# First attention of a two-sequence hybrid block: transposes in halves of 64 rows over shared pairs of banks

## The chip, the cores and the metric

One Trainium2 chip, all eight cores. Each core works on two of the sixteen sequences, with its own copy of the weights, and no core waits for another. The metric is the device time of the slowest core in microseconds.

## The reference

The input x is 16 sequences of 512 tokens with 128 features. Four layers follow one another, each with a layer norm in front and a residual:

```python
x = x + attn_a(_layernorm(x))   # 16 heads of 64, causal
x = x + ffn(_layernorm(x))      # 8 experts, the best 2 of each token
x = x + attn_b(_layernorm(x))   # 16 heads of 8, scores times a decay by distance
x = x + ffn(_layernorm(x))      # the same experts once more
```

The first attention, the one that is changed, computes

```python
q = (x @ Wq).reshape(B, S, H, dk); k = (x @ Wk)...; v = (x @ Wv)...
scores = jnp.einsum('bqhd,bkhd->bhqk', q / math.sqrt(dk), k)
scores = scores + jnp.where(causal, 0.0, -jnp.inf)
attn = jax.nn.softmax(scores, axis=-1)
out = jnp.einsum('bhqk,bkhd->bqhd', attn, v).reshape(B, S, H * dv)
return x + out @ Wo
```

(the inner residual adds the normalised x).

## The kernel before

A core's two sequences are two lanes. Each lane goes through the same list of numbered slots: the head of the first attention, its 64 units (16 heads of 4 tiles of 128 queries), a tail with the first experts, then the same for the second attention. `run` writes this order out by hand for every engine: slot after slot, in each slot lane 0 and then lane 1, which is 4 slots (OFFSET, one head) behind. In the slots in which both lanes are in their units, PE and VectorE have orders of their own (`both_a`), which take a step of both lanes together. There is no queue and no planner; an engine works through its list and waits on semaphores. A "step" below is one slot t of this stage, counted modulo 16; lane 0 is at its unit n = t, lane 1 at n = t - 4. Because 4 is one head, both lanes are at the same query tile i = t mod 4, with 128 (i + 1) columns of keys, and at heads of different parity: the 64 features of one lane's head lie in rows 0 to 63, those of the other's in rows 64 to 127.

A unit passes through the engines over several steps:

- step n, PE: scores of unit n (`scores_a`, L1120), three matmuls of 64 rows for the rounded and remaining parts of queries and keys, both lanes' alternating; VectorE: mask and row maximum (`mask_and_maximum`, L829) from the PSUM bank into `probs_a`;
- step n + 1, ScalarE: exponential with the row sum (`step_a`, L555);
- step n + 2, VectorE: reciprocal of the row sum (L818); GpSimd: normalisation (L419);
- step n + 3, PE: transposes of the unit's i + 1 blocks of 128x128 (`turn_a`, L1135);
- step n + 4, ScalarE: copy of the turned blocks from PSUM to `probs_t` (`step_a`, L547).

Behind the transposes of a step PE does the rest (`rest_a`): every fourth step (0, 4, 8, 12) the projection of the next pair's queries or keys of both lanes (P, L992 to L994, 512 columns; ScalarE rounds it, L526, VectorE splits off the remainder, L696); in steps 10 and 11 for lane 0 and 14 and 15 for lane 1 the values of four heads (V, L992 to L994, 256 columns); in steps 6 and 14 for lane 0 and 2 and 10 for lane 1 the products of a pair of heads' probabilities and values (PV, L1100, tiles of 64 columns).

Each lane has three banks R for scores and turned blocks, used in rotation, and one bank O for all else:

```python
def scores_bank(l, n):
    return R[l][2 * n % len(R[l])]
def turned_bank(l, stage, m):
    return R[l][(2 * (m + LAG[stage]) + 1) % len(R[l])]
```

So the transposes of a step go into the bank in which the scores of the step before lay, and wait for that lane's maximum (`max_ready`); the scores of a step go into the bank of the transposes of two steps before, and wait for ScalarE's copy (`pta_ready`). The functions that the change touches follow, and what calls them.

## Time and profile before

| | us |
|---|---|
| median of 3 runs (lowest, highest) | 422.05 (421.52, 422.06) |
| the profiled execution: its time, its span on the slowest core | 422.35, 420.3 |
| spans of the eight cores | 416.6 to 420.3 |
| PE busy in the span | 380.1 (90%) |
| ScalarE (ACT) busy | 266.6 (63%) |
| VectorE (DVE) busy | 249.4 (59%) |
| GpSimd (POOL) busy | 194.2 (46%) |
| the chain of work that ended last: share of PE | 72% |
| of it the transposes of the first attention (L1135), its scores (L1120) | 8%, 7% |

Busy shares are means over stages that have different limits. The first attention's units run from about 25 to 194 us. Matmuls are pipelined and the trace models their ends, so PE counts as busy while one matmul drains; "PEld" rows are the weight loads, which overlap matmuls and whose starts are the better clock of PE's progress. "issue" after an idle time means that the profile shows nothing that the engine waited for. Times in rows are microseconds from the span's start.

### The profile page before, as it was taken

The page shows a single profiled execution, that of the slowest core. Times are in us where ns is not written, and L with a number is a line of the kernel's source. Part 1 is how long each engine was busy: PE and PEld are TensorE (multiplying, and loading weights), DVE is VectorE, ACT ScalarE, POOL GpSimd, SP SyncE. Part 2 cuts the span into 40 slices and gives each one's busy share as a digit, 9 for nine tenths or more (in the row PEclk, how much of TensorE's full clock was granted, in tenths as well). Part 3 has the DMA queues.
Part 4 walks back from the last instruction along what each step waited for, and adds up shares of the span by engine and source line. Part 5 has one row for each costly group of instructions (what it writes and reads, how often), then busy time and mean ns, then how long its engine had stood idle before and what let it go on. Part 6 is the DMA issues. An engine that isn't in the chain of part 4 may idle for free.

```text
span 420.3 us, 9034 instructions; the slowest of 8 cores (416.6 to 420.3 us)
## 1 busy us (share of the span) xinstructions
PE 380.1 (90%) x2868; PEld 283.0 (67%) x2868; DVE 249.4 (59%) x985; ACT 266.6 (63%) x692; POOL 194.2 (46%) x315
## 2 busy tenths in 40 slices
PE   1499998999999999999899748999999999996996
PEld 1366765666666666567888635877877877864885
DVE  1876744544554455420367767876776877734684
ACT  1268987988888888873127422765675665662264
POOL 1623433333343334431000439999798797740000
PEclk9999999999999999999999996999999999998699
DMA  6710000000000000000000037212000000000001
GB/s 161 216 41 2 0 2 1 2 2 0 2 2 1 3 2 0 2 2 0 2 2 0 1 84 165 55 46 56 2 3 2 1 3 1 2 2 2 1 2 50
DMA packets 10990, 9.68 MB, mean 23 GB/s; under 512 B 2336, under 2 KB 8384, under 8 KB 10944
## 3 DMA queue, kind: packets, MB, share of 16 engines
q1 hardware_dynamic: 9600, 8.25, 8.1%
q10 hardware_dynamic: 1344, 0.85, 0.8%
q8 instruction: 24, 0.39, 0.4%
q14 instruction: 22, 0.18, 0.1%
HBM read 4.38 MB, written 0.52 MB: 12 GB/s over the span
## 4 chain that ended last, share of the span: by engine, by line
PE 72%; DVE 8%; issue 8%; ACT 6%; POOL 3%; DMA 2%; SPq 0%; DVEq 0%; POOLq 0%; ACTq 0%
PE R L1214 13%; PE R L1135 8%; PE O L1100 8%; PE R L1203 7%; PE R L1120 7%; PE O L1178 7%; PE O L992 3%; ACT units L555 3%; PE O L1165 3%; PE O L993 2%; PE O L994 2%; DMA tokens<-in 2%; PE O L1030 2%; PE R L992 2%; DVE tokens L716 2%
## 5 line engine op out<-in xcount | busy, mean ns | idle before, releaser
L419 POOL TENSOR_SCALAR units<-units,inverse_sum 128x128 f32<-128x128 f32 (+3 forms) x128 | 66.4, 532 | 105.2 <-DVE inverse_sum L818 104.7
L582 ACT ACTIVATE probs_t<-R 128x512 f32<-128x512 f32 x128 | 75.4, 600 | 52.1 <-PE R L1214 46.5
L901 DVE CUSTOM_DVE_ANT_0 units<-R,decay 128x512 f32<-128x512 f32 x128 | 85.6, 690 | 34.9 <-issue 29.8
L829 DVE CUSTOM_DVE_ANT_0 units<-R,causal 128x128 f32<-128x128 f32 (+3 forms) x128 | 57.9, 485 | 70.2 <-issue 43.4
L428 POOL TENSOR_SCALAR units<-units,max_b 128x512 f32<-128x512 f32 x128 | 87.2, 698 | 16.5 <-DVE max_b L901 16.2
L1214 PE MATMUL R<-ident,units 128*128 128x128 f32 x512 | 77.6, 275 | 1.9 <-DVE max_b L901 1.4
L555 ACT ACTIVATE units<-units,neg_max 128x128 f32<-128x128 f32 (+3 forms) x128 | 73.5, 574 | 5.3 <-DVE neg_max L829 5.2
L1214 PEld LDWEIGHTS R<-ident,units 128*128 128x128 f32 x512 | 63.1, 142 | 12.6 <-issue 4.4
L1203 PE MATMUL R<-k_pad,parts 128*128 128x512 f32 x128 | 62.2, 493 | 4.4 <-POOL k_pad L409 4.3
L547 ACT ACTIVATE probs_t<-R 128x128 f32<-128x128 f32 (+3 forms) x128 | 56.2, 444 | 4.1 <-PE R L1135 4.1
L1135 PE MATMUL R<-ident,units 128*128 128x128 f32 x320 | 50.7, 284 | 3.3 <-DVE neg_max L829 2.1
L1120 PE MATMUL R<-k_pad,parts 64*128 64x384 f32 (+3 forms) x384 | 49.6, 350 | 1.7 <-ACT probs_t L547 1.6
L1135 PEld LDWEIGHTS R<-ident,units 128*128 128x128 f32 x320 | 33.9, 141 | 19.1 <-issue 13.1
L1120 PEld LDWEIGHTS R<-k_pad,parts 64*128 64x128 f32 x384 | 30.8, 187 | 16.7 <-issue 13.1
L384 POOL TENSOR_TENSOR rstd<-var_eps,minus_half 128x4 f32<-128x4 f32 x8 | 8.2, 1026 | 68.4 <-DVE var_eps L710 68.4
L1100 PE MATMUL O<-probs_t,tokens 128*64 128x512 f32 (+3 forms) x256 | 38.0, 439 | 0.0
L1203 PEld LDWEIGHTS R<-k_pad,parts 128*128 128x128 f32 x128 | 24.8, 197 | 10.7 <-issue 9.8
L1178 PE MATMUL O<-probs_t,heads_a 128*32 128x256 f32 x512 | 30.9, 382 | 0.0
L1100 PEld LDWEIGHTS O<-probs_t,tokens 128*64 128x64 f32 x256 | 17.0, 136 | 19.6 <-issue 16.7
L555 ACT ACTIVATION_READ_ACCUMULATOR units<-units,neg_max 128x1 f32 x128 | 26.9, 210 | 0.0
L409 POOL TENSOR_SCALAR k_pad<-parts,head_rows 128x512 fp32r<-128x512 f32 x32 | 22.2, 695 | 6.4 <-DMA parts<-heads_a 6.4
L1178 PEld LDWEIGHTS O<-probs_t,heads_a 128*32 128x32 f32 x512 | 15.0, 109 | 10.9 <-issue 2.7
(135 smaller groups left out, 547.5 us busy)
## 6 DMA issues: line engine op xcount, KB each, us to landing
parts<-heads_a SPq DMA_DIRECT2D x32, 128.0 KB, 2.4
heads_a<-in SPq DMA_DIRECT2D x2, 512.0 KB, 9.5
tokens<-in SPq DMA_DIRECT2D x2, 256.0 KB, 7.0
probs_t<-in ACTq DMA_DIRECT2D x2, 256.0 KB, 6.7
probs_t<-in SPq DMA_DIRECT2D x2, 256.0 KB, 9.3
wo_sb<-in SPq DMA_DIRECT2D x1, 512.0 KB, 12.2
out<-tokens SPq DMA_DIRECT2D x4, 128.0 KB, 1.9
decay<-in SPq DMA_DIRECT2D x1, 448.0 KB, 6.6
```

What stands on the lines that cost most here:

```text
L419: nc.gpsimd.tensor_scalar(probs_a[l][:, m % P_SLOTS[A], 0:cols], probs_a[l][:, m % P_SLOTS[A], 0:cols], inverse_sum[l][:, m:m + 1], 1.0, A ...
L428: nc.gpsimd.tensor_scalar(logits_b[l][:, m % P_SLOTS[B], :], logits_b[l][:, m % P_SLOTS[B], :], -1.0, max_b[l][:, m:m + 1], ALU.mult, ALU. ...
L555: nc.scalar.activation(probs_a[l][:, e % P_SLOTS[A], 0:cols], probs_a[l][:, e % P_SLOTS[A], 0:cols], ACT.Exp, scale=-1.0, bias=neg_max[l][ ...
L582: nc.scalar.activation(probs_tb[l][:, t // 2 % PT_SLOTS_B, :, P * (i % 2):P * (i % 2) + P], turned_bank(l, B, t)[:, :].rearrange("p (j q) ...
L829: nc.vector.tensor_tensor_reduce(out=probs_a[l][:, n % P_SLOTS[A], 0:cols], in0=scores_bank(l, n)[:, 0:cols], in1=causal[:, SEQ - cols:SEQ ...
L901: nc.vector.tensor_tensor_reduce(out=logits_b[l][:, e % P_SLOTS[B], :], in0=scores_bank(l, e)[:, :], in1=decay[:, first:first + SEQ], scal ...
L1100: mm = nc.tensor.matmul(O[l][DK * hh:DK * hh + DK, P * j:SEQ], v_a[l][:, j, DK * (h % V_HEADS):DK * (h % V_HEADS) + DK], probs_t[l][:, h % ...
L1120: mm = nc.tensor.matmul(scores_bank(l, n)[:, 0:cols], q[rows, slot, queries], k[rows, slot, 0:cols], start=(which == 0), stop=(which == 2))
L1135: mm = nc.tensor.transpose(turned_bank(l, A, m)[:, P * j:P * j + P], probs_a[l][:, m % P_SLOTS[A], P * j:P * j + P], ident[:, :])
L1178: mm = nc.tensor.matmul(O[l][ROW * hh:ROW * hh + ROW, HALF * half:HALF * half + HALF], v_b[l][:, j, QUAD * g + hh:QUAD * g + hh + 2, :].re ...
L1203: nc.tensor.matmul(scores_bank(l, n)[:, :], q_stack[l][:, g, P * i:P * i + P], k_pad[l][:, (QUAD * g + hh) % K_SLOTS, :], start=True, stop ...
L1214: mm = nc.tensor.transpose(turned_bank(l, B, m)[:, P * j:P * j + P], logits_b[l][:, m % P_SLOTS[B], P * j:P * j + P], ident[:, :])
```

## The change

The six banks R become three pairs (`duo`), pair n holding bank n of both lanes. The scores of both lanes of a step lie in one pair, as before each in its lane's bank. A transpose is cut into two halves of 64 rows: each half loads 64 rows and 128 columns of the probabilities, moves 64 columns of the identity, and writes to the bank of its own, rows 0 to 63 to the pair's first bank and rows 64 to 127 to its second. Both lanes' turned blocks share the pair, lane 0 in columns 0 to 255 of both banks and lane 1 in columns 256 to 511. So the waits follow slots and not units: the first transposes of a step wait for both lanes' maxima of the step before, and ScalarE's copy of either lane waits until both lanes are turned. The copy reads both banks in runs of 64. ScalarE gets an order of its own for steps of both lanes: the two copies first, then lane 0's exponential and its rounding of parts, values and pairs, then lane 1's. Two waits are new elsewhere: the first scores wait for all of the split fused weights, and lane 0's first experts for lane 1's last copy.

```diff
+HALF_P = P // 2
...
-        R = [[pb(f"R{l}{n}") for n in range(3)] for l in LANES]
+        duo = [ctx.enter_context(nc.psum_tensor(f"R{n}", [P, 2, SEQ], f32)) for n in range(3)]
+        R = [[t[:, l, :] for t in duo] for l in LANES]
...
-        def scores_bank(l, n):
-            return R[l][2 * n % len(R[l])]
+        def scores_bank(l, stage, n):
+            at = n + OFFSET * l if stage == A else n
+            return R[l][2 * at % len(R[l])]
...
+        def turned_halves(l, m, blocks):
+            at = m + LAG[A] + OFFSET * l
+            return duo[(2 * at + 1) % len(duo)][:, :, HALF * l:HALF * l + HALF_P * blocks]
+        def scored_before(l, at):
+            return min(max(at - OFFSET * l, 0), UNITS)
+        def turned_before(l, at):
+            return min(max(at - OFFSET * l - LAG[A], 0), UNITS)
...
-            def step_a(l, n):
...
+            def copy_turned(l, n, other):
                 t = n - LAG[A] - 1
                 if 0 <= t < UNITS:
                     h, i = unit_a(t)
                     act.wait_ge(ta_done[l], t + 1)
+                    if 0 <= other - LAG[A] - 1 < UNITS:
+                        act.wait_ge(ta_done[1 - l], other - LAG[A])
...
-                    nc.scalar.activation(probs_t[l][:, h % PT_SLOTS_A, 0:i + 1, P * i:P * i + P],
-                                         turned_bank(l, A, t)[:, 0:P * (i + 1)].rearrange("p (j q) -> p j q", q=P), ACT.Copy).then_inc(pta_ready[l], 1)
+                    nc.scalar.activation(probs_t[l][:, h % PT_SLOTS_A, 0:i + 1, P * i:P * i + P].rearrange("p j (a c) -> p a j c", a=2),
+                                         turned_halves(l, t, i + 1).rearrange("p a (j c) -> p a j c", c=HALF_P), ACT.Copy).then_inc(pta_ready[l], 1)
...
+            def both_a(n):
+                for l in LANES:
+                    copy_turned(l, n[l], n[1 - l])
+                for l in LANES:
+                    rest_a(l, n[l])
...
             def expert_half(l, stage, n):
+                if (l, stage, n) == (0, A, 0):
+                    pe.wait_ge(pta_ready[1], UNITS)
...
             def scores_a(units):
...
-                    if n >= LAG[A] + 2:
-                        pe.wait_ge(pta_ready[l], n - LAG[A] - 1)
-                    elif n >= len(R[l]):
-                        pe.wait_ge(max_ready[l], n - len(R[l]) + 1)
+                    if n == 0:
+                        pe.wait_ge(fused_split, FUSED_GROUPS)
+                    at = n + OFFSET * l
+                    turned = [turned_before(x, at - 1) for x in LANES]
+                    if turned[0] == 0:
+                        if n >= len(duo):
+                            pe.wait_ge(max_ready[l], n - len(duo) + 1)
+                    else:
+                        for x in LANES:
+                            if turned[x] and (len(units) == 1 or x == l):
+                                pe.wait_ge(pta_ready[x], turned[x])
...
-            def turn_a(l, n):
+            def turn_a(l, n, at, others):
                 m = n - LAG[A]
...
-                    if n - 1 < UNITS:
-                        pe.wait_ge(max_ready[l], n)
-                    else:
-                        pe.wait_ge(pta_ready[l], m - len(R[l]) + 1)
-                    for j in range(i + 1):
-                        mm = nc.tensor.transpose(turned_bank(l, A, m)[:, P * j:P * j + P], probs_a[l][:, m % P_SLOTS[A], P * j:P * j + P], ident[:, :])
-                    mm.then_inc(ta_done[l], 1)
+                for x in others:
+                    if scored_before(x, at) > scored_before(x, at - 1):
+                        pe.wait_ge(max_ready[x], scored_before(x, at))
+                    elif turned_before(x, at - 2):
+                        pe.wait_ge(pta_ready[x], turned_before(x, at - 2))
+                to, of = turned_halves(l, m, i + 1), probs_a[l][:, m % P_SLOTS[A], :]
+                for j in range(i + 1):
+                    for half in range(2):
+                        rows = slice(HALF_P * half, HALF_P * half + HALF_P)
+                        mm = nc.tensor.transpose(to[:, half, HALF_P * j:HALF_P * j + HALF_P], of[rows, P * j:P * j + P], ident[rows, rows])
+                mm.then_inc(ta_done[l], 1)
+            def turn_lanes(n, at):
+                first = True
+                for l in sorted(n):
+                    if 0 <= n[l] - LAG[A] < UNITS:
+                        turn_a(l, n[l], at, LANES if first else [])
+                        first = False
...
             def both_a(n):
                 scores_a([(l, n[l]) for l in LANES if n[l] < UNITS])
-                for l in LANES:
-                    turn_a(l, n[l])
+                turn_lanes(dict(enumerate(n)), n[0])
```

## Rows read from the trace of the kernel before

**Rows 1.** Slowest core: span in us and mean granted TensorE clock.
```profile
core 0: 420.3 us, clock 0.974
```

**Rows 2.** Busy time of each engine by stretch of the span, with the granted clock.
```profile
core 0: us, PE busy (x) PEld busy (x) DVE busy (x) ACT busy (x) POOL busy (x), PEclk, DMA share, GB/s
...
100.70:142.50 41.80, 40.80 (x289) 26.89 (x288) 21.32 (x105) 36.57 (x113) 16.57 (x32) 1.00 0.01 2
244.80:251.80 7.00, 2.85 (x12) 1.70 (x12) 4.21 (x8) 1.37 (x2) 0.67 (x2) 1.00 0.51 115
251.80:258.60 6.80, 5.44 (x16) 3.69 (x17) 3.88 (x12) 1.19 (x2) 6.13 (x11) 0.50 0.79 179
```

**Rows 3.** Groups by line: busy us, mean ns; idle before, releaser.
```profile
L547 ACT ACTIVATE probs_t<-R 128x128 f32<-128x128 f32 (+3 forms) x128 | 56.2, 444 | 4.1 <-PE R L1135 4.1
L1135 PE MATMUL R<-ident,units 128*128 128x128 f32 x320 | 50.7, 284 | 3.3 <-DVE neg_max L829 2.1 <-POOL units L419 1.0
...
L1135 PEld LDWEIGHTS R<-ident,units 128*128 128x128 f32 x320 | 33.9, 141 | 19.1 <-issue 13.1 <-POOL units L419 3.2
```

**Rows 4.** Weight loads in order of time: start us, us from first to last.
```profile
98.37 0.53 PEld L1120 LDWEIGHTS R<-k_pad,parts 64*128 64x128 f32 x6
...
101.58 0.19 PEld L992 LDWEIGHTS O<-parts,wqk_hi 128*128 128x128 f32 x1
...
103.43 0.41 PEld L1120 LDWEIGHTS R<-k_pad,parts 64*128 64x128 f32 x6 [0.37 <-issue]
...
105.50 0.86 PEld L1135 LDWEIGHTS R<-ident,units 128*128 128x128 f32 x8 [0.25 <-issue]
106.53 0.20 PEld L1100 LDWEIGHTS O<-probs_t,tokens 128*64 128x64 f32 x4 [0.17 <-issue]
...
108.83 0.53 PEld L1120 LDWEIGHTS R<-k_pad,parts 64*128 64x128 f32 x6 [0.17 <-issue]
...
113.16 0.42 PEld L1120 LDWEIGHTS R<-k_pad,parts 64*128 64x128 f32 x6 [0.37 <-issue]
...
118.57 0.53 PEld L1120 LDWEIGHTS R<-k_pad,parts 64*128 64x128 f32 x6 [0.17 <-issue]
...
121.13 0.20 PEld L1135 LDWEIGHTS R<-ident,units 128*128 128x128 f32 x2 [0.41 <-issue]
121.30 0.19 PEld L992 LDWEIGHTS O<-parts,wqk_hi 128*128 128x128 f32 x1
...
122.89 0.41 PEld L1120 LDWEIGHTS R<-k_pad,parts 64*128 64x128 f32 x6 [0.36 <-issue]
...
125.79 0.19 PEld L992 LDWEIGHTS O<-wv_hi,parts 128*128 128x128 f32 x1
...
126.69 0.20 PEld L1100 LDWEIGHTS O<-probs_t,tokens 128*64 128x64 f32 x4
...
129.00 0.53 PEld L1120 LDWEIGHTS R<-k_pad,parts 64*128 64x128 f32 x6 [0.17 <-issue]
...
133.88 0.42 PEld L1120 LDWEIGHTS R<-k_pad,parts 64*128 64x128 f32 x6 [0.37 <-issue]
...
140.18 0.53 PEld L1120 LDWEIGHTS R<-k_pad,parts 64*128 64x128 f32 x6
```

**Rows 5.** VectorE in order of time: ends of maxima, splits of parts.
```profile
120.93 0.08 DVE L829 DVE_READ_ACCUMULATOR2_ANT neg_max<- 128x1 f32 x1
...
124.37 0.08 DVE L829 DVE_READ_ACCUMULATOR2_ANT neg_max<- 128x1 f32 x1
...
124.97 0.68 DVE L696 TENSOR_TENSOR k_pad<-O,k_pad 128x512 fp32r<-128x512 f32 x1
```

**Rows 6.** Matmuls in order of time: scores, then projections.
```profile
108.83 0.96 PE L1120 MATMUL R<-k_pad,parts 64*128 64x512 f32 x6
...
111.90 0.40 PE L993 MATMUL O<-parts,wqk_hi 128*128 128x512 f32 x1
112.14 0.40 PE L994 MATMUL O<-parts,wqk_lo 128*128 128x512 f32 x1
```

More of the change, by code:

```diff
@@ L283, in product_bank, with turned_bank @@
             return R[l][n % len(R[l])]
-        def scores_bank(l, n):
-            return R[l][2 * n % len(R[l])]
-        def turned_bank(l, stage, m):
-            return R[l][(2 * (m + LAG[stage]) + 1) % len(R[l])]
+        def scores_bank(l, stage, n):
+            at = n + OFFSET * l if stage == A else n
+            return R[l][2 * at % len(R[l])]
+        def turned_bank(l, m):
+            return R[l][(2 * (m + LAG[B]) + 1) % len(R[l])]
+        def turned_halves(l, m, blocks):
[5 more added lines that the diff above has]
+            return min(max(at - OFFSET * l - LAG[A], 0), UNITS)
         def run(head_a, unit_a, tail_a, head_b, unit_b, tail_b, both_a=None):
@@ L563, in step_a @@
                     keep_pair(l, n // (2 * TILES) - 1)
+            def step_a(l, n):
+                copy_turned(l, n, n + OFFSET * (l or -1))
+                rest_a(l, n)
+            def both_a(n):
[3 more added lines that the diff above has]
+                    rest_a(l, n[l])
             def keep_quad(l, g):
@@ L661, in tail_b @@
                 mixture(l, B, k)
-            run(head_a, step_a, tail_a, head_b, step_b, tail_b)
+            run(head_a, step_a, tail_a, head_b, step_b, tail_b, both_a)
         @block.vector
@@ L900, in step_b @@
                     first = P * (TILES - 1 - i)
-                    nc.vector.tensor_tensor_reduce(out=logits_b[l][:, e % P_SLOTS[B], :], in0=scores_bank(l, e)[:, :], in1=decay[:, first:first + SEQ],
+                    nc.vector.tensor_tensor_reduce(out=logits_b[l][:, e % P_SLOTS[B], :], in0=scores_bank(l, B, e)[:, :], in1=decay[:, first:first + SEQ],
                                                    scale=1.0, scalar=-3e38, op0=ALU.mult, op1=ALU.max,
@@ L1119, in scores_a @@
                         q, k = (q_lo if which == 2 else q_hi)[l], (k_lo if which == 1 else k_hi)[l]
-                        mm = nc.tensor.matmul(scores_bank(l, n)[:, 0:cols], q[rows, slot, queries], k[rows, slot, 0:cols], start=(which == 0), stop=(which == 2))
+                        mm = nc.tensor.matmul(scores_bank(l, A, n)[:, 0:cols], q[rows, slot, queries], k[rows, slot, 0:cols], start=(which == 0), stop=(which == 2))
                         if which == 2:
                             mm.then_inc(sa_done[l], 1)
-            def turn_a(l, n):
+            def turn_a(l, n, at, others):
                 m = n - LAG[A]
-                if 0 <= m < UNITS:
-                    i = unit_a(m)[1]
-                    pe.wait_ge(norm_ready[l], m + 1)
-                    if n - 1 < UNITS:
-                        pe.wait_ge(max_ready[l], n)
-                    else:
-                        pe.wait_ge(pta_ready[l], m - len(R[l]) + 1)
-                    for j in range(i + 1):
-                        mm = nc.tensor.transpose(turned_bank(l, A, m)[:, P * j:P * j + P], probs_a[l][:, m % P_SLOTS[A], P * j:P * j + P], ident[:, :])
-                    mm.then_inc(ta_done[l], 1)
+                i = unit_a(m)[1]
+                pe.wait_ge(norm_ready[l], m + 1)
+                for x in others:
[15 more added lines that the diff above has]
+                        first = False
             def rest_a(l, n):
@@ L1148, in step_a @@
                 scores_a([(l, n)] if n < UNITS else [])
-                turn_a(l, n)
+                turn_lanes({l: n}, n + OFFSET * l)
                 rest_a(l, n)
@@ L1202, in step_b @@
                         pe.wait_ge(decayed[l], n - len(R[l]) + 1)
-                    nc.tensor.matmul(scores_bank(l, n)[:, :], q_stack[l][:, g, P * i:P * i + P], k_pad[l][:, (QUAD * g + hh) % K_SLOTS, :],
+                    nc.tensor.matmul(scores_bank(l, B, n)[:, :], q_stack[l][:, g, P * i:P * i + P], k_pad[l][:, (QUAD * g + hh) % K_SLOTS, :],
                                      start=True, stop=True).then_inc(sb_done[l], 1)
@@ L1213, in step_b @@
                     for j in range(TILES):
-                        mm = nc.tensor.transpose(turned_bank(l, B, m)[:, P * j:P * j + P], logits_b[l][:, m % P_SLOTS[B], P * j:P * j + P], ident[:, :])
+                        mm = nc.tensor.transpose(turned_bank(l, m)[:, P * j:P * j + P], logits_b[l][:, m % P_SLOTS[B], P * j:P * j + P], ident[:, :])
                     mm.then_inc(tb_done[l], 1)
```

11 lines of the change are left out of this document (6 added, 5 removed).

## The prediction

> **What bounds the kernel now.** I read the cores first [rows 1]: the slowest core's span is 420.3 us and the execution took 422.35 us, 1.7 us outside the span and 0.3 us above the median of the three runs shown, 422.05. Then the stage that the change touches, in one stretch of 16 steps in the middle of the first attention [rows 2]: PE is busy 40.80 us of 41.80, ScalarE 36.57, VectorE 21.32, GpSimd 16.57, and the granted clock is 1.00. So PE sets the pace, and ScalarE has 5.2 us of air in 41.8. The groups of instructions [rows 3] say what of it the change touches: 320 transposes of 128x128 blocks on PE, 50.7 us of busy time, and ScalarE's 128 copies of them.
>
> The weight loads in order of time [rows 4] show how PE spends it. Steps come in pairs. An odd step has hardly any work behind its transposes (at most the values of one lane); an even step has projections (P) or the products of probabilities and values (PV). The first load of the scores of the odd steps falls at 98.37, 103.43, 108.83, 113.16, 118.57, 122.89, 129.00, 133.88 and 140.18 us: pairs of 5.06, 5.40, 4.33, 5.41, 4.32, 6.11, 4.88 and 6.30 us, 41.81 together. I predict these eight numbers anew.
>
> Two more things are to be seen there. Where the kind of tile changes, the next load waits: the last of eight transposes' loads starts 0.86 - 0.14 = 0.72 us after 105.50, and the next load, of a 64-column tile, comes at 106.53, 0.31 us on, where the next load of the same kind would come after about 0.11 us. Scores to transposes and back are two such joints in each step. And at step 8 of the sixteen (118.57) PE does not wait for itself: its second pair of transposes starts at 121.13, 0.12 us after VectorE's second maximum ended (120.93 + 0.08) [rows 5], and that is 2.56 us after the scores of the step before began.
>
> **The transposes.** Each block becomes two halves, so 320 pairs of load and matmul become 640. Eight blocks' loads span 0.72 us in seven gaps; two blocks' loads start 0.20 - 0.14 = 0.06 us apart [rows 4]. So a load takes 0.057 us when it is first, and in the steady state a block takes (0.72 - 0.06)/6 = 0.11 us: what sets the pace is the matmul with 128 moving columns, not the load. A half moves 64 columns, 0.055 us by that. Whether the two halves of a block run side by side the trace of before does not show for transposes; the score matmuls, which also sit in 64-row tiles of two banks, do: six of 512 columns take 0.96 us, where unpaired matmuls of 512 columns start 0.24 us apart [rows 6], which would be 5 x 0.24 + 0.40 = 1.6 us. So the bounds of a block are 0.057 us (side by side, then the load sets it) and 0.11 us (one after the other, no gain). The nearest row is the scores', same tile height and two banks, so I take 0.057.
>
> A rule speaks against it. The Trainium skill, page "TensorE: Matmul & The Clock Gate", section "LDWEIGHTS (loading the stationary operand)", has a load take its columns divided by 1.2 ns, whatever the rows; a half still loads 128 columns, so a block would stay at 107 ns and the time would be the second rival's. The scores' loads agree with it (six in 0.41 us, three pairs 0.11 us apart), the transposes' loads at 0.06 us do not.
>
> **The joints.** Scores and transposes now share the 64-row tile, so the joint between them should go, and the one from transposes to the next scores in odd steps; instead every even step has a joint between transposes and P or V. Its length is 0.31 us less the 0.055 us by which the last matmul is shorter: 0.255 us.
>
> **The new wait.** Both lanes' turned blocks share a pair of banks, in which both lanes' scores of the step before lay. So the first transposes now wait for the maxima of both lanes; before, lane 0's went ahead while VectorE worked on lane 1. Behind that wait on PE stand both lanes' transposes and the P or PV of the step. From the first load of the odd step's scores to the even step's transposes this chain takes, with 512 columns, the 2.56 us above; with 256 columns the second maximum ends at 124.37 + 0.08, plus 0.12, less 122.89: 1.68 us [rows 4, 5]. PE's own way there is now shorter: with 512 columns some 0.6 us of scores, two pairs of halves at 0.06 and three short score pairs at 0.11, 1.0 us; with 256 columns 103.43 to 105.50 less one joint and six times 0.05 us, 1.5 us [rows 4]. So VectorE's chain is what ends last in every pair, and most of what PE saves turns into this wait.
>
> **The sum, pair by pair.** Transposes to the next kind of load: two blocks a lane 3 x 0.057 + 0.255 = 0.43 us; four blocks a lane 7 x 0.057 + 0.255 = 0.65. Work behind: P of both lanes 122.89 - 121.30 = 1.59 us, with its wait for the values' copy 103.43 - 101.58 = 1.85; PV 108.83 - 106.53 = 2.30; V 126.69 - 125.79 = 0.90 [rows 4]. Steps 15 to 1: 2.56 + 0.43 + 1.85 = 4.84. Steps 1 to 3: lane 1's PV needs the split of its part, and the two splits end at 124.97 + 0.68 = 125.65, 1.08 us after the moment 124.57 at which the transposes could start [rows 5], 1.17 with the signal: 1.68 + 1.17 + 2.30 = 5.15. Steps 3 to 5: 2.56 + 0.43 + 1.59 = 4.58. Steps 5 to 7: 1.68 + 0.65 + 2.30 = 4.63. Steps 7 to 9: 4.58. Steps 9 to 11: 1.68 + 0.65 + 0.90 + 2.30 = 5.53. Steps 11 to 13: 4.58 without a wait for the values' copy, 4.88 as now with it; I take 4.73. Steps 13 to 15: 5.53. Together 39.57 us, 2.24 less than 41.81. The odd steps' own V lies inside the 2.56 us.
>
> The stage has 64 steps of both or one lane; the first five and the last ones wait for other things, so I count 3.5 such stretches: 3.5 x 2.24 = 7.8 us. 422.35 - 7.8 = 414.5 in the profiled execution's terms, 414.3 against the median. Without the halves' own gain, the share of the joints is nearly nothing, since it vanishes in VectorE's chain.
>
> **What costs nothing.** ScalarE's copies stay 128 of the same sizes, 444 ns in the mean [rows 3]; the source lies in two banks and the runs are 64 long instead of 128. No row shows runs of 64; the four existing forms, one to four runs of 128, are the nearest, and put no price on a run; even 0.1 us a copy would be 16 x 2 x 0.1 = 3.2 us in a stretch, against ScalarE's air of 39.57 - 36.57 = 3.0 us, so what shows is between nothing and some 0.7 us in all. I take nothing. Copying both lanes first makes the second lane's copy earlier and its exponential no later than the maximum allows: nothing, 0.2 us either way a stretch. The wait of the first scores for all split weights and that of lane 0's experts for lane 1's last copy come after other waits that end later: nothing.
>
> **Rivals.** (1) PE's saving is not eaten: then a stretch falls until ScalarE is full, 36.57 us, and the time by 3.5 x 5.24 = 18 us, to 404. Against it stands the chain of 2.56 us, which is VectorE's and not changed. (2) The halves run one after the other or the loads set 0.11 us: short transposes 3 x 0.11 + 0.31 = 0.64 us, long 1.08; the pairs grow by 4 x 0.21 + 3 x 0.43 = 2.1 us a stretch (the pair 1 to 3 hides it under the split), the gain is 0.1 us, and the time 421.7. (3) Slower: the halves don't overlap and, the kinds of number differing (scores rounded, probabilities plain), the joint between scores and transposes stays too. Then the coupling alone is left: in the pairs with 256 columns PE's own way to the transposes stays 105.50 - 103.43 = 2.07 us instead of 1.68 [rows 4], in four pairs 1.6 us more, while P follows two short blocks without a joint, 4 x 0.2 less: about 0.8 us a stretch over rival 2, 2.8 us in all, 424.5. It decides from the point where a block takes 0.11 us and the joint 0.3. (4) The clock: with PE waiting 2.56 - 1.0 = some 1.5 us in half of the pairs the granted clock may fall to the lower of its two levels (1.00 is 2.4 GHz, 0.50 is 1.2), as it did at 251.8 us after 7 us in which PE was busy for 2.85 [rows 2]; a stretch as that one's 6.8 us would cost up to half its length, 3.4 us, and three of them bring the time above that of before. Against it: behind each of these waits stand 2 to 3 us of unbroken work, P or PV.
>
> **Numbers.** The forecast, 412.5 to 417: 0.68. Between it and no gain (a block of 0.07 to 0.1 us): 0.09. Rival 1, or part of it: 0.06. Rival 2: 0.08, three quarters of it within 0.2%, which is about what a measurement of this kernel can tell from no change. Rival 3: 0.06. Rival 4: 0.03. So faster 0.85, same 0.06, slower 0.09. The range 411 to 420.5 takes in the forecast, most of the cases between, and a part of rival 1.
>
> **What would show it.** Right: loads of the halves in pairs a few ns apart, pairs 0.06 us apart; transposes of even steps starting 0.12 us after the second lane's maximum, with PE idle before them; pairs of steps of 4.6, 5.15 and 5.5 us; ScalarE busy about 36.6 of 39.6 us. Wrong: loads of halves 0.05 us or more apart within a pair, a joint of 0.3 us ahead of the transposes, a clock below 1.00 before 190 us, or copies longer than now.

## The result, and the profile after

The changed kernel takes 414.62 us (median; 413.62 to 415.08) against 422.06 for the kernel before, run on the same chip: a ratio of 0.9826, 95% interval 0.9803 to 0.9849, or 7.4 us less. The forecast was 414.3, in a range of 411.0 to 420.5. The profiled execution took 414.96 us; its slowest core is number 6. In a few executions of these kernels the cores of a whole die ran at a lower clock and took longer; the medians hold them, the ratios leave them out.

The cores' view of the changed kernel, and then its windows, over the middle stretch from the first load of the scores of one step 15 to the next; the columns are those of [rows 1] and [rows 2].

```profile
core 6: 412.9 us, clock 0.970
```

```profile
95.21:135.14 39.93, 35.94 (x369) 25.06 (x368) 21.45 (x104) 36.97 (x113) 16.56 (x32) 1.00 0.01 2
```

The stretch took 41.81 us before and takes 39.93 now. PE was busy for 40.80 of it [rows 2], and is for 35.94: it shed 4.9 us of work and the stretch only 1.9, so 4.0 us of idle time stand where 1.0 stood. ScalarE's busy time has hardly moved (36.57 to 36.97), and the clock is at its higher level throughout. In the groups of instructions, the lines that answer to [rows 3]:

```profile
L563 ACT ACTIVATE probs_t<-R 128x128 f32<-128x128 f32 (+3 forms) x128 | 49.3, 444 | 4.3 <-PE R L1180 4.1
L1180 PE MATMUL R<-ident,units 64*128 64x64 f32 x640 | 33.7, 227 | 12.7 <-DVE neg_max L860 10.0 <-POOL units L435 0.9
```

There are 640 transposes for 320, with 33.7 us of busy time for 50.7, and the copies still take 444 ns in the mean: runs of 64 elements instead of 128, from two banks, put nothing on them. The last columns say where much of the saving went: PE now waits 10.0 us in all for VectorE's maxima (2.1 before). The weight loads in order of time, for comparison with [rows 4]:

```profile
95.21 0.53 PEld L1161 LDWEIGHTS R<-k_pad,parts 64*128 64x128 f32 x6
...
97.13 0.41 PEld L1161 LDWEIGHTS R<-k_pad,parts 64*128 64x128 f32 x6
97.78 0.35 PEld L1180 LDWEIGHTS R<-ident,units 64*128 64x128 f32 x8 [0.24 <-issue]
98.20 0.19 PEld L1023 LDWEIGHTS O<-parts,wqk_hi 128*128 128x128 f32 x1
...
98.54 0.19 PEld L1025 LDWEIGHTS O<-parts,wqk_lo 128*128 128x128 f32 x1
99.20 0.19 PEld L1023 LDWEIGHTS O<-parts,wqk_hi 128*128 128x128 f32 x1 [0.47 <-issue]
...
100.10 0.42 PEld L1161 LDWEIGHTS R<-k_pad,parts 64*128 64x128 f32 x6 [0.37 <-issue]
...
100.87 0.49 PEld L1161 LDWEIGHTS R<-k_pad,parts 64*128 64x128 f32 x6
101.79 0.60 PEld L1180 LDWEIGHTS R<-ident,units 64*128 64x128 f32 x16 [0.44 <-issue]
...
105.30 0.53 PEld L1161 LDWEIGHTS R<-k_pad,parts 64*128 64x128 f32 x6 [0.17 <-issue]
105.89 0.38 PEld L1180 LDWEIGHTS R<-ident,units 64*128 64x128 f32 x4
106.18 0.42 PEld L1161 LDWEIGHTS R<-k_pad,parts 64*128 64x128 f32 x6
107.88 0.35 PEld L1180 LDWEIGHTS R<-ident,units 64*128 64x128 f32 x8 [1.28 <-issue]
108.30 0.18 PEld L1023 LDWEIGHTS O<-parts,wqk_hi 128*128 128x128 f32 x1
```

Three readings. The halves: 16 loads of an even step in 0.60 us, (0.60 - 0.14)/15 = 0.031 us from one to the next (0.14 us is the last load itself), so a block takes 0.061 us where it took 0.11. The joint: the scores that follow an odd step's transposes do so without the 0.3 us of before; those at 106.18 come 0.05 us after the last of the four loads (105.89 + 0.38 - 0.14 = 106.13). The new wait: at 107.88 PE has loaded nothing for 1.28 us, and VectorE in order of time shows what ended that wait (it answers to [rows 5]):

```profile
107.07 0.08 DVE L860 DVE_READ_ACCUMULATOR2_ANT neg_max<- 128x1 f32 x1
...
107.68 0.08 DVE L860 DVE_READ_ACCUMULATOR2_ANT neg_max<- 128x1 f32 x1
```

The second lane's maximum ends at 107.76, and the transposes start 0.12 us later, 2.58 us after the scores at 105.30 began. The waits of PE between 50 and 180 us name the same one first (columns: total, times, longest):

```profile
PE R L1180 <- DVE neg_max L860: 8.0, 12, 1.2
```

Between the first loads of the scores of the odd steps the eight pairs of the stretch took, in us:

| pair of steps | 15 to 1 | 1 to 3 | 3 to 5 | 5 to 7 | 7 to 9 | 9 to 11 | 11 to 13 | 13 to 15 | sum |
|---|---|---|---|---|---|---|---|---|---|
| before | 5.05 | 5.40 | 4.33 | 5.41 | 4.32 | 6.11 | 4.88 | 6.31 | 41.81 |
| forecast | 4.84 | 5.15 | 4.58 | 4.63 | 4.58 | 5.53 | 4.73 | 5.53 | 39.57 |
| after | 4.88 | 5.20 | 4.59 | 4.67 | 4.58 | 5.57 | 4.87 | 5.57 | 39.93 |

### The profile page after: what moved, and what is told of

Read it like the earlier page. It is cut to its first block, busy times and chain, and to the rows that moved or that the text cites. A ratio compares the mean times of both kernels' runs of the same rounds, so it can differ in the third digit from the quotient of the medians.

```text
span 412.9 us, 9712 instructions; the slowest of 8 cores (409.3 to 412.9 us)
## 1 busy us (share of the span) xinstructions
PE 361.5 (88%) x3188; PEld 276.5 (67%) x3188; DVE 250.3 (61%) x985; ACT 267.2 (65%) x692; POOL 194.2 (47%) x315
## 4 chain that ended last, share of the span: by engine, by line
PE 71%; issue 10%; DVE 9%; ACT 5%; DMA 3%; POOL 2%; SPq 0%; DVEq 0%; ACTq 0%; POOLq 0%
PE R L1266 14%; PE R L1255 8%; PE O L1230 7%; PE O L1133 6%; PE R L1161 6%; PE R L1180 5%; PE O L1023 5%; PE O L1024 3%; PE O L1025 3%; PE O L1217 3%; DMA tokens<-in 3%; ACT units L576 2%; PE O L1063 2%; PE R L1023 2%; DVE tokens L747 2%
## 5 line engine op out<-in xcount | busy, mean ns | idle before, releaser
L1266 PE MATMUL R<-ident,units 128*128 128x128 f32 x512 | 78.0, 276 | 1.9 <-DVE max_b L932 1.8
L1266 PEld LDWEIGHTS R<-ident,units 128*128 128x128 f32 x512 | 63.5, 142 | 12.5 <-issue 5.0
L563 ACT ACTIVATE probs_t<-R 128x128 f32<-128x128 f32 (+3 forms) x128 | 49.3, 444 | 4.3 <-PE R L1180 4.1
L1161 PE MATMUL R<-k_pad,parts 64*128 64x384 f32 (+3 forms) x384 | 48.6, 347 | 0.6 <-ACT probs_t L563 0.5
L1180 PE MATMUL R<-ident,units 64*128 64x64 f32 x640 | 33.7, 227 | 12.7 <-DVE neg_max L860 10.0
L1180 PEld LDWEIGHTS R<-ident,units 64*128 64x128 f32 x640 | 28.5, 138 | 21.9 <-issue 15.3
## 6 DMA issues: line engine op xcount, KB each, us to landing
probs_t<-in SPq DMA_DIRECT2D x2, 256.0 KB, 10.2
```

The costliest lines, as they stand in the source:

```text
L1161: mm = nc.tensor.matmul(scores_bank(l, A, n)[:, 0:cols], q[rows, slot, queries], k[rows, slot, 0:cols], start=(which == 0), stop=(which == 2))
L1180: mm = nc.tensor.transpose(to[:, half, HALF_P * j:HALF_P * j + HALF_P], of[rows, P * j:P * j + P], ident[rows, rows])
L1266: mm = nc.tensor.transpose(turned_bank(l, m)[:, P * j:P * j + P], logits_b[l][:, m % P_SLOTS[B], P * j:P * j + P], ident[:, :])
```

## The experiments

The measure below is the time, and beside it the length of the three whole stretches of 16 steps (from the first load of the scores of step 15, 31 and 47 to that of 31, 47 and 63), on a core whose granted clock is 1.00 there. These lengths agree between such cores of one run within 0.1 us, which is finer than the ratios' intervals. They leave out the opening steps, in which the clock falls on some cores of every kernel here, before too.

| kernel | time, us | ratio to before, 95% interval | three stretches, us | their sum |
|---|---|---|---|---|
| before | 422.06 | | 43.04, 41.81, 39.99 | 124.84 |
| ScalarE's order alone | 419.97 | 0.9940 (0.9921 to 0.9959) | 41.68, 41.65, 39.31 | 122.64 |
| order and coupling, whole transposes | 421.65 | 0.9985 (0.9969 to 1.0002) | 42.07, 42.09, 39.73 | 123.89 |
| the change | 414.62 | 0.9826 (0.9803 to 0.9849) | 40.18, 39.93, 37.76 | 117.87 |
| the change with ScalarE's old order | 416.54 | 0.9862 (0.9843 to 0.9881) | 41.06, 40.08, 38.46 | 119.60 |
| halves by rows | 415.07 | 0.9831 (0.9809 to 0.9853) | 40.23, 39.99, 37.85 | 118.07 |
| both halves from the lower rows | 425.98 | 1.0099 (1.0067 to 1.0131) | 41.87, 41.82, 39.68 | 123.37 |
| every half twice | 422.58 | 1.0005 (0.9986 to 1.0024) | 41.95, 41.93, 39.77 | 123.65 |
| the change, maximum delayed | 421.19 | 0.9981 (0.9964 to 0.9998) | 41.55, 41.23, 39.41 | 122.19 |
| before, maximum delayed | 424.44 | 1.0052 (1.0035 to 1.0068) | 43.53, 42.24, 40.39 | 126.16 |
| projections first | 416.48 | 0.9863 (0.9844 to 0.9881) | 40.95, 39.63, 37.13 | 117.71 |
| exponentials last | 412.26 | 0.9775 (0.9751 to 0.9799) | 39.30, 39.27, 37.71 | 116.28 |
| both orders | 409.21 | 0.9686 (0.9662 to 0.9709) | 38.37, 37.02, 35.89 | 111.28 |
| both orders, from step 16 | 408.26 | 0.9656 (0.9642 to 0.9670) | 38.40, 37.03, 35.90 | 111.33 |

**ScalarE's order alone.** The kernel before, with ScalarE taking both lanes' copies first.

```diff
+            def both_a(n):
+                for l in LANES:
+                    copy_turned(l, n[l])
+                for l in LANES:
+                    rest_a(l, n[l])
...
-            run(head_a, step_a, tail_a, head_b, step_b, tail_b)
+            run(head_a, step_a, tail_a, head_b, step_b, tail_b, both_a)
```

> The kernel before with ScalarE's new order alone (both copies, then lane 0's exponential and the rest, then lane 1's); its banks, whole transposes and waits by lane stay. Theory: 421.5 to 422.3 us, no change that can be measured. Rival: the order alone gains 1 to 3 us, 419 to 421 us, most of it in the stretch in which ScalarE prepares the decay (steps 20 to 24).

It is 2.2 us faster: the rival held. The stretches say where: 1.36 us in the first, 0.16 in the second, 0.68 in the third. In the first, behind step 20, ScalarE computes the decay table of the second attention. ScalarE's rows of the kernel before (core 0) and then of this one (core 5), in order of time:

```profile
68.36 1.05 ACT L539 ACTIVATE decay<-decay,neg_alpha 128x896 f32<-128x896 f32 x1 [1.84 <-DVE neg_alpha L684]
69.31 0.26 ACT L547 ACTIVATE probs_t<-R 128x128 f32<-128x128 f32 x1
...
70.17 0.26 ACT L547 ACTIVATE probs_t<-R 128x128 f32<-128x128 f32 x1
```

```profile
66.05 0.45 ACT L544 ACTIVATE probs_t<-R 128x128 f32<-128x128 f32 x2 [0.56 <-PE R L1147]
67.33 1.05 ACT L550 ACTIVATE decay<-decay,neg_alpha 128x896 f32<-128x896 f32 x1 [0.84 <-DVE neg_alpha L696]
```

Before, ScalarE waits 1.84 us for the decay's input, computes it, and only then makes the two copies for which PE's next scores wait (at 70.55, after 0.76 us of idle time). With the copies first, they are made 1.3 us ahead of the decay, and the pair of steps from 19 to 21 takes 4.34 us instead of 4.75, the next 5.40 instead of 6.19.

**Order and coupling without the halves.** The changed kernel with whole 128-row transposes in the lane's own bank; the waits for both lanes and ScalarE's order stay. ScalarE's copy, left out below, reads the one bank in runs of 128 again.

```diff
-            return duo[(2 * at + 1) % len(duo)][:, :, HALF * l:HALF * l + HALF_P * blocks]
+            return duo[(2 * at + 1) % len(duo)][:, l, 0:P * blocks]
...
-                    for half in range(2):
-                        rows = slice(HALF_P * half, HALF_P * half + HALF_P)
-                        mm = nc.tensor.transpose(to[:, half, HALF_P * j:HALF_P * j + HALF_P], of[rows, P * j:P * j + P], ident[rows, rows])
+                    mm = nc.tensor.transpose(to[:, P * j:P * j + P], of[:, P * j:P * j + P], ident[:, :])
```

> The changed kernel with whole transposes of 128 rows, each lane's into a bank of its own as before; the waits for both lanes' maxima and turned blocks and ScalarE's new order stay. Theory, that the new wait costs 0.7 to 0.8 us a stretch of 16 steps and the halves and the joints more than pay for it: 424 to 425 us, slower than the kernel before by 0.5 to 0.7%, with joints of 0.26 to 0.55 us back between scores and transposes. Rival, that the wait costs nothing and the whole gain is the halves': 422 us within 0.4. Third: ScalarE's order gives the gain, then 415 to 418.

421.65 us: the coupling is not free, but the expectation had left out that the order pays for it. Against the order alone the coupling costs 1.7 us, 0.4 us in each stretch. In the middle one that is the pairs 3 to 5 and 7 to 9, 4.54 us each for 4.34 and 4.33, where the transposes now start 2.56 us after the scores of the step before, and not 1.96; in the other six pairs nothing.

**The change with ScalarE's old order.** The three waits and the halves stay; ScalarE again takes lane 0's whole step, then lane 1's.

```diff
             def both_a(n):
                 for l in LANES:
                     copy_turned(l, n[l], n[1 - l])
-                for l in LANES:
                     rest_a(l, n[l])
```

> The changed kernel with ScalarE's old order within a step (lane 0's copy, exponential and the rest, then lane 1's). Theory of the prediction, that the order is worth next to nothing, 0.2 us a stretch at most: 414.6 to 415.5 us. Rival, raised by the run with the coupling alone, which was 3 us faster than expected: the order is worth 2 to 3 us, 416.5 to 418 us, with ScalarE waiting for lane 1's transposes behind lane 0's work.

1.9 us slower than the change, 1.7 in the three stretches: the rival held. Taken from either side, then, the order is worth 1.7 to 2.2 us of the 7.4, and the halves with the coupling that they need are worth the rest: 122.64 - 117.87 = 4.8 us in three stretches.

**Halves by rows.** First the lower halves of all blocks of a lane, then the upper ones.

```diff
-                for j in range(i + 1):
-                    for half in range(2):
+                for half in range(2):
+                    for j in range(i + 1):
```

> The changed kernel with one edit: of a unit's halves all lower ones go first, then all upper ones, so that neighbours sit in the same 64 rows; loads, matmuls, banks, waits and tile kind are the same. Theory, that a half gains because its neighbour in the other rows runs beside it: a half then takes 0.055 us, a block 0.11, and the time goes to 420 to 422 us, the second rival's. Rival, that halves run one after the other and are merely short (0.03 us each, as the changed kernel's loads are spaced): nothing changes, 414.6 us within 0.5, and the loads stay 0.03 us apart.

No difference that the runs can tell: the theory's 420 to 422 us did not come. Neighbours in the program's order now sit in the same rows, and PE still starts eight loads in 0.36 us (this kernel's core 3; the same row of the change has 0.35):

```profile
97.68 0.36 PEld L1180 LDWEIGHTS R<-ident,units 64*128 64x128 f32 x8 [0.24 <-issue]
```

The starts are no longer even, though: in the second half of a 16-load row they come in pairs 1 to 7 ns apart and 0.06 us from pair to pair, as if each tile took its own halves in turn. So this order did not put the two tiles' halves one after the other, and the run tells nothing on what happens if they are. The next one does.

**Both halves from the lower rows.** Each block's two halves both load rows 0 to 63, so that all transposes use one and the same 64-row tile.

```diff
-                        rows = slice(HALF_P * half, HALF_P * half + HALF_P)
+                        rows = slice(0, HALF_P)
```

> The changed kernel in which both halves of a block load rows 0 to 63, so that all transposes of the stage sit in one and the same 64-row tile (the upper 64 queries of a tile get the lower ones' probabilities; the rest, the number of instructions, banks and waits are unchanged). Theory of the prediction, two tiles side by side: a half takes 0.055 us alone, a block 0.11, loads 0.055 us apart, 420 to 422 us. Rival, raised by the run with halves by rows: a half of 64 columns takes 0.03 us whatever ran before it; loads stay 0.03 us apart and the time 414.6 us within 0.6.

The row of the same step (core 1):

```profile
99.03 0.57 PEld L1180 LDWEIGHTS R<-ident,units 64*128 64x128 f32 x8
```

(0.57 - 0.14)/7 = 0.061 us from half to half, twice the 0.030 of the change, and the stretches are within 0.3 us of those with whole transposes. This shows that without two tiles at work at once nothing is left of the halves' gain. Page "TensorEngine Tiling (Array Packing)" of the Trainium skill, section "Key Properties", has different tiles carry out loads and matmuls in parallel, and the trace agrees. By its stretches alone the kernel would be 5.5 us slower than the change, at 420.1; its 425.98 lies outside the expectation and above the time of before. What the traces show beside it is the clock: on six of the cores it fell to 0.50 after 34 us, on core 1 for 10.2 us:

```profile
150.00:161.00 11.00, 8.95 (x87) 6.67 (x87) 6.29 (x33) 9.82 (x31) 4.12 (x8) 1.00 0.01 1
162.00:172.00 10.00, 10.00 (x55) 7.23 (x55) 2.69 (x13) 6.38 (x20) 3.25 (x7) 0.50 0.01 2
```

The same work that other cores do in 39.68 us takes this core 44.24 in the third stretch.

**Every half twice.** Each half's load and matmul issued two times, so the tile kinds and their joints are those of the change and a block takes about as long as before, 0.12 us for 0.11.

```diff
+                        for again in range(2):
+                            mm = nc.tensor.transpose(to[:, half, HALF_P * j:HALF_P * j + HALF_P], of[rows, P * j:P * j + P], ident[rows, rows])
```

> The changed kernel with each half issued twice, to the same place: the joints are those of the changed kernel, a block takes twice its 0.061 us, as long as the whole block of before or a little longer. Theory: the joints' own share is nearly nothing because it vanishes in VectorE's chain; transposes of even steps grow by 0.24 and 0.49 us, 2.4 to 2.9 us a stretch, and the time goes to 421.5 to 424.5 us. Rival, that the joints carry a good part of the gain: 417 to 420 us.

422.58 us, within the expectation, and the stretches are those of the whole transposes (123.65 against 123.89). But the pairs of steps show that this is two effects that cancel. First the whole transposes (core 5), then the halves twice (core 3), in the pair 5 to 7:

```profile
112.34 0.42 PEld L1161 LDWEIGHTS R<-k_pad,parts 64*128 64x128 f32 x6 [0.37 <-issue]
...
114.42 0.86 PEld L1178 LDWEIGHTS R<-ident,units 128*128 128x128 f32 x8 [0.25 <-issue]
```

```profile
112.86 0.42 PEld L1161 LDWEIGHTS R<-k_pad,parts 64*128 64x128 f32 x6 [0.36 <-issue]
...
114.55 1.10 PEld L1181 LDWEIGHTS R<-ident,units 64*128 64x128 f32 x32
```

Without the joints of the odd step the transposes start 1.69 us after its scores instead of 2.08, although the halves' time is given back, and the pair takes 5.17 us instead of 5.41. Against it, the pairs 3 to 5 and 7 to 9 take 4.83 and 4.84 us instead of 4.54: there PE waits for the maximum anyway, and then the doubled halves last longer (0.47 us for 0.28 from first to last load) and a joint of 0.21 us to P follows where 0.11 us passed. So the joints gain in some pairs what they and the longer blocks cost in others. What the joints add when the halves are fast no run shows.

**The maximum delayed,** in the changed kernel and in the one before: one more addition of 128x128 on VectorE between the two lanes' maxima, 0.20 us from its start to the next instruction's.

```diff
-                for l in LANES:
-                    mask_and_maximum(l, n[l])
+                mask_and_maximum(0, n[0])
...
+                nc.vector.tensor_tensor(idle[:, :], causal[:, 0:P], causal[:, 0:P], ALU.add).then_inc(idle_done, 1)
+                mask_and_maximum(1, n[1])
```

> The changed kernel with one more instruction on VectorE in each step of both lanes, between lane 0's maximum and lane 1's: a sum of two 128x128 blocks into a tile that nobody reads, about 0.2 to 0.28 us (the nearest row of before is a product and sum of 128x128 blocks, 15.8 us for 56). Theory, that VectorE's chain ends last in every pair of steps: eight pairs a stretch grow by it, 3.5 stretches: 5.5 to 8 us more, 420 to 422.5 us. Rival, that PE's own work or ScalarE sets the pace: less than 1.5 us more.

> The kernel before with the same additional instruction on VectorE. Theory: there only the pairs of steps 3 to 5 and 7 to 9 wait for a maximum, and lane 0's transposes do not wait for lane 1's, so 0.5 us a stretch, 1 to 2.5 us in all, 423 to 424.5 us; a third or less of what the changed kernel loses. Rival, that VectorE is equally near the path in both: the same 5.5 to 8 us as in the changed kernel.

6.6 and 2.3 us, both within the expected range. In cores without a fall of the clock the three stretches grew by 4.3 us in the changed kernel and by 1.3 in the one before: the same 0.20 us reach the end three times as often. PE's waits between 50 and 180 us, first of the changed kernel with the delay (core 3), then of the kernel before with it (core 2):

```profile
PE R L1185 <- DVE neg_max L862: 14.5, 24, 1.4
```

```profile
PE R L1140 <- DVE neg_max L831: 2.9, 9, 0.4
```

That is the new wait of the forecast shown from its other side: what delays VectorE delays seven of the eight pairs of the middle stretch, by 0.12 to 0.22 us each. The pair 11 to 13 did not grow (4.87 us); there PE waits for ScalarE's copy of the values. The opening steps 3 to 15 add 0.7 us (27.0 us for 26.3, both without a fall). The rest of the 6.6 us goes with the clock, which on five cores of the changed kernel with the delay fell to 0.50 at 37 to 40 us and again between 68 and 121 us; each of these later falls made a stretch 1.3 to 1.5 us longer. Without the clock it would have been about 5.0 us by these rows, below the expected 5.5 to 8: that the total lies in the range is in part luck.

**Projections first, exponentials last, and both.** If PE waits for VectorE, work that needs no maximum can stand ahead of the transposes: P. And if ScalarE's order is worth 2 us, a better one may be worth more: exponentials behind the roundings that free PE's bank.

```diff
             def both_a(n):
                 scores_a([(l, n[l]) for l in LANES if n[l] < UNITS])
+                for l in LANES:
+                    project_next(l, n[l])
                 turn_lanes(dict(enumerate(n)), n[0])
                 for l in LANES:
-                    rest_a(l, n[l])
+                    rest_a(l, n[l], False)
```

> The changed kernel with PE's projections P of both lanes (two times 512 columns, 1.59 us from the first transposes' end to the next scores before) put ahead of the transposes of their step, so that they lie in the time in which PE waits for both lanes' maxima. Theory (with the wait covered, ScalarE ends last: it is busy 37.0 of 40.0 us in a middle stretch of the changed kernel, and its copies stand ahead of the parts that P's bank must be read into before the next use): the time falls by little, 413 to 414.5 us against 414.6. Rival (PE's wait for VectorE's chain of 2.56 us is all that holds the pairs 3 to 5, 7 to 9 and 11 to 13): about 1 us in each of three pairs a stretch, 3.5 stretches, so 404 to 409 us.

```diff
                 for l in LANES:
-                    rest_a(l, n[l])
+                    keep(l, n[l])
+                for l in LANES:
+                    exponential(l, n[l])
```

> The changed kernel with ScalarE's order of a step as copies of both lanes, then the rounding of parts, values and pairs of both lanes, then both exponentials (in the changed kernel lane 0's exponential stands ahead of the rounding, and waits for lane 0's maximum). Theory (ScalarE's order is worth what its waiting ahead of the roundings costs PE, as the two runs on the order showed with 1.9 and 2.2 us): 411.5 to 414 us. Rival (the order of the change took all that there is to take): 414.3 to 415.5 us.

> Both edits together: PE's projections ahead of the transposes, and ScalarE's exponentials behind copies and roundings. Theory (each engine's order holds the other back, so that the gain is more than the sum of the two): 404 to 410 us; ScalarE's 37.0 us of busy time in a stretch of 39.9 us allow at most 3 us a stretch, 10 us in all, so not below 404. Rival (the two add up, or ScalarE's own work keeps the pairs where they are): within 1 us of the better one of the two alone.

Exponentials last: 412.26 us, as the theory had it, and with PE's wait for the maxima as long as in the change (7.9 us). What goes is the other wait of PE: in the change the second projection at 99.20 comes 0.47 us late, behind ScalarE's copy of the values out of that bank. Here it follows in step:

```profile
95.67 0.19 PEld L1028 LDWEIGHTS O<-parts,wqk_hi 128*128 128x128 f32 x1
...
96.01 0.19 PEld L1030 LDWEIGHTS O<-parts,wqk_lo 128*128 128x128 f32 x1
96.25 0.19 PEld L1028 LDWEIGHTS O<-parts,wqk_hi 128*128 128x128 f32 x1
```

The pairs 15 to 1 and 11 to 13 take 4.58 and 4.57 us, the same as 3 to 5.

Projections first: 416.48 us, 2 us outside the expectation and slower than the change. The three stretches say that the edit itself gains next to nothing (117.71 against 117.87): ScalarE's copies now wait for transposes that stand behind P, and P for ScalarE. ScalarE's and PE's waits between 50 and 180 us (core 1):

```profile
ACT probs_t L563 <- PE R L1180: 10.9, 6, 3.1
```

```profile
PE O L1023 <- ACT tokens L531: 3.9, 5, 1.0
PE O L1133 <- ACT probs_t L563: 3.3, 3, 1.1
```

The loss lies earlier, in the opening, where the clock fell on all eight cores and steps 3 to 15 take 29.3 to 30.8 us, for 26.3 to 27.8 in the change; the windows on core 1:

```profile
42.00:44.00 2.00, 1.65 (x14) 0.92 (x12) 1.93 (x10) 2.00 (x7) 1.18 (x4) 1.00 0.00 0
44.00:46.00 2.00, 0.69 (x3) 0.69 (x4) 2.00 (x8) 2.00 (x8) 0.47 (x2) 0.80 0.00 0
46.00:48.00 2.00, 2.00 (x12) 1.66 (x12) 0.16 (x3) 1.89 (x6) 1.15 (x2) 0.50 0.00 0
```

Both: 409.21 us, 5.4 less than the change, where the two edits alone gave +1.9 and -2.4. So each order did hold the other back, as the theory said: the three stretches together became 0.2 and 1.6 us shorter by one edit alone and 6.6 by both. ScalarE is now all but full in the middle stretch, 35.83 of 37.02 us (core 7):

```profile
94.41:131.43 37.02, 35.26 (x370) 25.39 (x370) 23.26 (x104) 35.83 (x113) 16.75 (x32) 1.00 0.01 2
```

**Both orders, from step 16.** The clock fell in the opening with both orders too, so the projections go first only from step 16 on.

```diff
+                ahead = n[0] >= 16
+                if ahead:
+                    for l in LANES:
+                        project_next(l, n[l])
```

> Both orders, but the projections ahead of the transposes only from step 16 on; the first eleven steps of both lanes keep the order of the changed kernel. In the run with both orders from the start the granted clock fell to 0.50 at 44 to 46 us on five of the eight cores, on the slowest until 52 us, after PE had been busy for 1.08 and 1.46 us of two stretches of 2 us, and from step 3 to step 15 it took 30.0 us; with the exponentials last alone these steps took 28.1 us, with no fall after 42 us on any core. Theory (that fall comes from the projections waiting ahead of the transposes in the opening steps, where ScalarE is late with the copy out of their bank): no fall from 42 to 52 us, steps 3 to 15 in about 28 us, and the time 2 us less, 406.5 to 408. Rival (the fall, and the 2 us, come from ScalarE's order or from the opening itself): the clock still falls there and the time stays at 409 to 410.

Between 42 and 52 us the clock is 1.00 on all eight cores (on one it comes back from an earlier fall just after 42), and steps 3 to 15 take 25.5 to 28.1 us by core instead of 26.5 to 30.0. The three stretches did not change. By its ratio the kernel takes 407.7 us, 1.3 less than with the projections first throughout: the theory's direction and less than its 2 us, with intervals that overlap a little. On some cores the clock now falls later, on the slowest at 169 to 176 us. That the projections' wait set off the fall in the opening fits the one profiled execution of each kernel; more is not shown. The kernel beats the change by 1.7%.

## Why the forecast came out, and where it did not

**The halves** were sized rightly. A block takes 0.061 us for the 0.057 put down, and the run with one tile shows that the two tiles are the reason. The forecast's picture, pairs of loads a few ns apart and 0.06 us from pair to pair, is that of the odd steps (0 to 6 ns in a pair); in even steps the loads come evenly, every 0.03 us. Behind these, the joint to the next kind of load is 0.21 us for 0.255 put down (108.30 less 107.88 + 0.35 - 0.14), and the sixteen loads span 0.46 us for 0.40: their sum, 0.67 for 0.65, came out by two misses that cancel. The rule of the page "TensorE: Matmul & The Clock Gate", section "LDWEIGHTS (loading the stationary operand)", of the Trainium skill, to which the second rival answers, gives by an estimate 107 ns for each load of 128 columns; the rows have 61 ns from load to load even in one tile, and the measurement decides.

**The joints** went where forecast, but the reason given for their share of nearly nothing, that it vanishes in VectorE's chain, does not hold in the pairs with 256 columns. With joints PE's own way ends last there, at 2.08 us, half a microsecond behind the second maximum (1.57); without them it is 1.69 (every half twice). In sum the share is nothing as long as a block takes as long as before, because the short pairs lose what the long ones gain.

**The new wait** was the forecast's central step, and holds pair by pair: 2.56 us predicted from the odd step's scores to the even step's transposes, 2.56 to 2.58 measured, 1.68 and 1.69 to 1.70 for the short ones. Of the 4.9 us that PE shed in a stretch 3.0 turned into idle time, and waits for the maxima grew by 2.2 of these (PE's waits in the middle stretch: 2.8 us for 0.6). The delayed maximum shows the chain from its other end. That VectorE's chain ends last in every pair was too much: 11 to 13 hangs on ScalarE too.

**The sum by pairs** came out 0.36 us a stretch too good, 39.57 for 39.93. Four tenths of that is one term, the pair 11 to 13: of 4.58 without and 4.88 with a wait for the values' copy I took the middle, and it was 4.87. The wait was all there, and exponentials last shows that it hangs on ScalarE's order (4.57). The pair 15 to 1 came out, 4.88 for 4.84, only with ScalarE's new order; with the old one it takes 5.05.

**ScalarE's order** is the step that failed: "nothing, 0.2 us either way a stretch". Measured, it is 2.2 us on the kernel before and 1.9 us in the change, 1.4 or 0.9 of it in the first stretch. The forecast looked at the middle stretch alone, where the order is worth 0.15 us, and multiplied it by 3.5. The first stretch has an instruction that the middle one has not, the decay table, behind a wait of 1.84 us in front of the copies for which PE waits; and in the third, in the pair 11 to 13, no projections are left, and in the kernel before PE's loads stand idle for 0.59 us until ScalarE's copy of lane 1, behind lane 0's exponential and values, is made (3.45 us; 3.03 with the order alone). The two misses are of opposite sign. For the three stretches the forecast's step gave 3 x 2.24 = 6.7 us to the halves and their wait; these gave 4.8, and the order 2.2, together 7.0. Without the order the time would have been 416.5, still in the range. So it is luck that the number came within 0.3 us.

**The coupling** without the halves was priced in the third rival: 0.8 us a stretch over the second. That makes 42.5 us; the run has 42.09, 0.4 us over the order alone, all of it in two pairs of the eight. The rival's 2.07 us from scores to transposes in the pairs with 256 columns did come, 2.08; but it is 2.08 without the coupling too, since PE's own way is what ends last, so these pairs cost no more than before.

**The clock,** fourth rival, did not strike the three stretches of the change: no core shows less than 1.00 between 34 and 190 us. The forecast's sign of being wrong, a clock below 1.00 before 190 us, is there all the same: on seven of the eight cores it fell to 0.50 for 3.4 us at 28 to 30 us, and there steps 3 to 15 take 27.3 to 27.8 us, for 26.3 on the core without. In the kernel before three cores have such a fall, two of them at that place, the slowest among them; so it is no part of the difference between the slowest cores, and whether the change makes it more frequent is not shown. Later the clock struck neighbours of the change: the run with one tile, the delayed maximum, and the old order (four cores, at 170 to 174 us), at 1.3 to 4.6 us a time, and projections first in the opening. Its chance of 0.03 was low for a kernel that moves work out of PE.

**No saving eaten,** the first rival at 404, was wrong as the change stands, but it named where the next 6 to 7 us lay: both orders reach 37.0 us a stretch with ScalarE 97% busy, close to its 36.57.

## What to carry to other kernels

When an engine at 98% sheds work, take from the trace the next chain that ends at the same place and forecast step by step, as here VectorE's 2.56 us; three fifths of the saving turned into idle time, most of it this wait. Look through every stretch in which a new order of an off-path engine will run, not only a typical one: a single long instruction ahead of copies that the bound engine needs was worth eight times what the order gives in the typical one. And look at two engines' orders together: the projections ahead of the wait cost 1.9 us alone, a fall of the clock included, and with ScalarE's order matched to them gained 3.

## What the runs showed of the hardware that was not expected

Loads for two 64-row tiles start every 0.03 us in even steps, and in odd steps in pairs 0 to 6 ns apart with some 0.06 us from pair to pair. A block takes 0.06 us either way, and also when the program's order puts all of one tile first. In one tile a half with 64 moving columns takes 0.061 us, its load of 128 columns included.

The granted clock fell to 0.50 in the middle of the stage in kernels that differ from the change by a few instructions, on some cores and not on others that run the same program: with one tile, after PE had been busy for 8.95 of 11 us; and, in the opening with projections first, in 2 us in which PE was busy for 0.69 and otherwise waited for ScalarE. A fall cost 1.3 to 1.5 us in a stretch where it lasted 3.4, and 4.6 where it lasted 10.2. What sets off those that follow no long wait of PE stays open.
